# Loading and splitting the weights of two experts in the last stage instead of in the second front

### Which function is being tuned?

```python
def _moe(xf, gate_w, w1, w2, w3):        # layer 1
    top_w, top_i = _gate(xf, gate_w)     # softmax, top 6 of 32
    ...                                  # rows sorted by expert, at most 512 each
    h = silu(einsum('ecd,edi->eci', xb, w1)) * einsum('ecd,edi->eci', xb, w3)
    ob = einsum('eci,eid->ecd', h, w2)
    ...                                  # weighted sum back to the rows
shared = silu(xf @ sw1) * (xf @ sw3) @ sw2
x = x + L0_ffn(L0_cond(x, fside, fside, ...))
x = x + L1_ffn(L1_cond(x, fside, fside, ...))
```

### What was edited?

Pieces 43 to 50 (experts 2 and 3) are no longer loaded and split in the second front, whose loads now stop at piece 42. The last stage begins its one piece per block in its first block and not in its fourth, and begins it with piece 43. The low half of these eight pieces is made by VectorE and not by GpSimd, and the high half by one ScalarE pass and not by two. All later pieces keep their engines; in a given block the last stage works on a piece five places earlier in the list.

```diff
     for m, e in enumerate([32, 33] + list(range(32))):
         for c in range(4):
-            pool = 2 <= m < SLOTS1
+            pool = 2 <= m < 4
...
         if j == 28:
-            yield from loads(2, 51)
+            yield from loads(2, 43)
...
         if 1 <= s < 3:
             yield from splits(1)
-        yield from loads(2, 51)
+        yield from loads(2, 43)
...
-        if j >= 3:
-            ready = 63 + 4 * ((j - 5) // 4) if j >= 5 else 59
-            yield from weights(1, min(ready, len(PIECES)))
+        ready = 63 + 4 * ((j - 5) // 4) if j >= 5 else 59
+        yield from weights(1, min(ready, len(PIECES)))
```

### What did one profiled run look like?

The page is one execution under the profiler, slowest core; times in us unless marked ns, Lnnn a source line. Parts: engine busy times, 40 slices in busy tenths (PEclk is TensorE's granted clock), DMA queues, the critical chain, the costliest instruction groups (busy, mean ns, idle before and its releaser), DMA issues.

```text
span 1555.3 us, 23674 instructions
## 1 busy us (share of the span) xinstructions
PE 1326.5 (85%) x8228; PEld 807.1 (52%) x8228; DVE 998.9 (64%) x1752; ACT 738.1 (47%) x1259; POOL 596.2 (38%) x462
## 2 busy tenths in 40 slices
PE   0046565599998599899899999999999999999997
PEld 0023252244444365566566666666666666666664
DVE  8999988979898568888644444444444444444422
ACT  3466664645544453342255444544445444454432
POOL 2243443453332344330134444444444444444443
PEclk9987866899999799999999999999999999999999
DMA  3557546688896576551258999899998889999864
GB/s 104 171 162 200 145 116 132 134 187 185 220 248 162 173 223 190 154 145 50 95 129 191 212 193 212 201 200 210 199 208 200 197 211 200 206 202 198 175 106 74
DMA packets 224178, 269.12 MB, mean 173 GB/s; under 512 B 148608, under 2 KB 148736, under 8 KB 223936
## 3 DMA queue, kind: packets, MB, share of 16 engines
q1 hardware_dynamic: 187408, 175.58, 44.0%
q0 software_dynamic: 36656, 92.03, 28.9%
HBM read 167.87 MB, written 70.32 MB: 153 GB/s over the span
## 4 chain that ended last, share of the span: by engine, by line
PE 70%; DVE 21%; issue 5%; ACT 2%; DMA 1%; POOL 0%; SPq 0%; POOLq 0%; DVEq 0%; ACTq 0%
PE psG L1832 40%; PE psO L1881 21%; DVE wkFD L1371 5%; PE psH L1849 3%; DVE wkFD L1353 2%; PE psX L1793 2%; DVE wkFN L1346 2%; DVE wkFD L1342 2%; DVE wkFN L1378 1%; DVE wkFN L1356 1%; DVE wkFD L1363 1%; DVE Wlo L1632 1%; DVE H L1651 1%; PE psX L1731 1%; PE psX L1720 1%
## 5 line engine op out<-in xcount | busy, mean ns | idle before, releaser
L1832 PE MATMUL psG<-Whi,XSp 128*128 128x352 f16 (+2 forms) x3000 | 669.4, 329 | 10.7 <-issue 10.4
L1832 PEld LDWEIGHTS psG<-Whi,XSp 128*128 128x128 f16 x3000 | 295.2, 99 | 209.4 <-issue 33.9
L1881 PE MATMUL psO<-Whi,HS 128*128 128x512 f16 (+1 forms) x1180 | 389.2, 382 | 0.5 <-DVE OB L1671 0.5
L1832 PE MATMUL psG<-Wlo,XSp 128*128 128x352 f16 (+2 forms) x1500 | 387.9, 329 | 0.0
L1072 POOL DMA_INDIRECT out<-OB,posb x128 | 202.7, 1584 | 412.0 <-ACT OB L1279 412.0
L1632 DVE SCALAR_TENSOR_TENSOR Wlo<-ST,Whi 128x1088 f16<-128x1088 f32 (+1 forms) x116 | 149.7, 1291 | 218.3 <-ACT Whi L1225 212.5
L1651 DVE SCALAR_TENSOR_TENSOR H<-H,psG 128x352 f32<-128x352 f32 (+1 forms) x215 | 105.4, 490 | 232.7 <-ACT H L1244 227.2
L1881 PE MATMUL psO<-Wlo,HS 128*128 128x512 f16 (+1 forms) x590 | 225.7, 382 | 0.0
L1244 ACT ACTIVATE H<-psG 128x352 f32<-128x352 f32 (+1 forms) x215 | 95.2, 443 | 237.8 <-PE psG L1832 235.9
L1832 PEld LDWEIGHTS psG<-Wlo,XSp 128*128 128x128 f16 x1500 | 149.1, 99 | 93.2 <-issue 6.6
L1881 PEld LDWEIGHTS psO<-Whi,HS 128*128 128x128 f16 x1180 | 116.8, 99 | 117.4 <-issue 4.1
(11 more groups left out here) (219 smaller groups left out, 1549.4 us busy)
## 6 DMA issues: line engine op xcount, KB each, us to landing
ST<-W SPq DMA_DIRECT2D x130, 544.0 KB
ST<-W SPq DMA_DIRECT2D x23, 512.0 KB
slots<-OB SPq DMA_DIRECT2D x39, 256.0 KB
wkK<-fT SPq DMA_DIRECT2D x32, 256.0 KB
xrows<-XG SPq DMA_DIRECT2D x20, 256.0 KB, 3.7
y0rows<-x SPq DMA_DIRECT2D x8, 512.0 KB, 5.2
y0rows<-OB POOLq DMA_DIRECT2D x16, 256.0 KB, 4.4
out<-OB SPq DMA_DIRECT2D x16, 256.0 KB
```

The lines of the kernel that those rows point to most:

```text
L1832: op = M.matmul(o, hx[:, x, q * P:q * P + P], w(half_, off + c, nn), start=first, stop=last)
L1881: op = M.matmul(psO[bank(o)][:, :], hs(n)[:, x, q * P:q * P + P], columns[n](half_, off0 + q * 512, 512), start=(q == 0 and x == 0 and hal ...
```

### What were the times without the change?

| | |
|---|---|
| time, median of 3 | 1557.64 us (1557.06 to 1558.87) |
| time of the profiled execution / its span | 1557.21 us / 1555.3 us |
| busy over the span: PE, DVE, ACT, POOL | 1326.5, 998.9, 738.1, 596.2 us |
| chain that ended last: PE, DVE, issue | 70%, 21%, 5% of the span |
| second front, 653 to 666 us (13 us): PE, DVE, ACT, POOL busy; granted clock | 10.37, 11.71, 4.58, 4.58 us; 0.87 |
| second front, 640 to 653 us (13 us): the same | 12.67, 11.23, 5.41, 5.08 us; 1.00 |
| last stage, 1020 to 1100 us (80 us): PE, DVE, ACT, POOL busy; granted clock | 80.00, 37.24, 39.71, 33.78 us; 1.00 |
| high half of a 128x1088 piece, ACT L1225 / second pass of pool pieces, ACT L1229 | 1099 ns / 1048 ns |
| low half of a piece: POOL L1026 / DVE L1632 | 2187 ns / 1291 ns |

### Did it help?

The kernel needs nearly the same time, 0.30% less.

The kernel after takes 1552.92 us (median of 9 runs, 1550.17 to 1554.56), the kernel before, run beside it, 1557.06 us (9 runs, 1555.46 to 1559.95): a ratio of 0.9970, with a 95% interval of 0.9960 to 0.9979, or about 4 us. Its profiled execution has a span of 1551.1 us.

The account below looks back on a forecast made before the run. TensorE bounds the last stage; in the second front it is nearly full but stops where VectorE is late. 4.8 us back, 1 to 2 from the clock, less 0 to 2 at the head: about 5 us less, 1552.5 us (1549 to 1556.5).

Parts of the forecast that it names:

- 4.8 us back at three stops of the front: Second front, without eight GpSimd subtractions: 2.07 us, 1.47 us and most of 1.31 us back at TensorE's stops.
- 1 to 2 us from the clock: Second front, stretch after the first stop: a shorter stop may keep up the granted clock of 0.87, giving 1 to 2 us.
- 0 to 2 us lost at the head of the last stage: Start of last stage: ScalarE must wait for the first weight load before copying the rows; 0 to 2 us allowed.
- 2.07 and 1.47 us back at two stops of 2.41 us: Second front, products at 648.87 and 703.00 us: without GpSimd's subtractions they return 2.07 and 1.47 us.
- Most of a stop of 1.31 us before the position matmuls: Second front, before 636.83 us: most of 1.31 us back, where a double split of ScalarE and GpSimd stood in the way.
- Eight more splits in the last stage cost nothing: Last stage: splits of about 1.1 us on ScalarE and 1.3 us on VectorE fit idle time; nothing counted.
- The way to a slower kernel: Last stage: late first load makes ScalarE hold back first blocks by 8 us or more, 1561 us; chance of slower 0.05.
- VectorE crawl while GpSimd works: Second front: VectorE slows while GpSimd makes a low half; the product takes 2.36 and 1.76 us, alone 0.29 us.

### Why was the prediction right, and where it was not?

The main cause: in the second front GpSimd's subtractions held up VectorE, and TensorE then stood waiting for VectorE. With the eight subtractions cut to one column, and everything else left in the front, the kernel took 1552.84 us beside 1558.49 of before; the whole change took 1552.92 beside 1557.06. In that kernel and after the change, the VectorE product of scores and mask that had taken 2.36 and 1.76 us beside a subtraction takes 0.29 us.

The forecast was 1552.5 us: 4.8 us back at three stops of the front, 1 to 2 us from the clock, 0 to 2 us lost at the head of the last stage. Point by point:

- *2.07 and 1.47 us back at two stops of 2.41 us, where VectorE's product of the router's scores and mask had waited for GpSimd.* The two stretches that end with these stops are shorter by 2.05 and 1.47 us. VectorE had no idle time between the product (at 648.87 and 703.00 us) and the copy of the logits that TensorE waited for (at 655.91 and 709.44 us), so that every microsecond there was TensorE's.
- *Most of a stop of 1.31 us before the position matmuls.* The 4.8 us count nearly all of it. Its stretch is shorter by 0.87 us, and by 0.64 us with the eight subtractions cut alone; the stop itself went to 0.62 us. TensorE waits there for two reductions of VectorE, to the mask and over it, and for the short addition behind them (`macc`), and starts 0.1 us after that addition in every trace. GpSimd held up the addition, 0.80 us before and 0.17 after, and hardly the reduction to the mask, 1.53 and 1.48 us.
- *Another 1 to 2 us from a granted clock of 0.87 after a stop.* This term was mis-sized: nothing of it is left in the stretch. With the stop cut to 0.35 us, a run of 24 gate and up matmuls took 3.58 us at a granted clock of 1.00, and not 5.26 us as before, but the next stop grew from 0.22 to 1.49 us, because VectorE sets the pace there and a faster TensorE only waits longer for it. With the eight subtractions cut and all else left in place, the matmuls took 3.58 us too, that next stop 1.90 us, and the stretch 9.64 us, exactly as before. The 9.22 us after the change, 0.42 us less, are by the trace ScalarE's doing: its cast for VectorE's next product no longer stands behind two passes over a piece.
- *Eight more splits in the last stage cost nothing, and its head loses 0 to 2 us.* From the row indices to the end it takes 796.26 us, 796.58 before. The first split began with ScalarE's activation just before it and no wait for the load, and TensorE was busy for 18.26 of its first 20 us in both kernels. With the pieces moved but GpSimd still making the low halves, the kernel took 1553.48 us: in that stage neither engine's extra work shows.
- *The way to a slower kernel, a first load that lands so late that ScalarE holds back the first blocks,* did not come about, for the same reason.

The front is 5.01 us shorter in the trace: 2.05, 1.47, 0.87 and 0.42 us in the stretches named, 0.22 us at one more stop, which the forecast left out, and 0.02 us lost elsewhere. That the forecast's sum of about 5 us fits so well is in part luck, as the errors of two terms nearly cancel: the clock gave nothing where 1 to 2 us were counted, and the head of the last stage lost nothing where 0 to 2 us were. Two parts of the change are not of equal weight. Moving the pieces brings the gain, on either engine. Giving them to VectorE while they stay in the front costs about 5 us (1563.39 beside 1558.49 us), which fits a sum by which VectorE then does 10.3 us of splits in place of stalls of which only about 4 us had reached TensorE.

The Trainium skill's page "SBUF — State Buffer", section "Who interferes with whom", calls the port pair that VectorE shares with GpSimd an exclusive lock and says: "Issue order, not op shape, decides who blocks." The trace agrees: the product that began after the subtraction ended 0.14 and 0.15 us after the subtraction's end. The forecast had VectorE crawl while GpSimd works; it stands still until GpSimd is done, and not at all in the reduction to the mask, one of which took 1.49 us within a subtraction (1.48 us alone).

### What carries over to other kernels?

An engine with little to do isn't free to take work from a busy one if the two get in each other's way: look for instructions of the busy engine whose duration differs from that of the same instruction elsewhere, and see what ran beside them. Move such side work to a stage where the busy engine of the pair has slack; which of the two then does it hardly matters. And count a stall as gain only where it reaches the engine that sets the pace.

### What was not expected of the hardware?

The granted clock fell after one stop of TensorE and not after another of the same length, and this cost next to nothing. The chain of waits from 601 us in the kernel after (start us, length us, what):

```profile
601.01 2.41 issue
603.42 1.09 PE psX L1719 x4
604.51 0.43 PE psO L1764 x4
604.94 4.40 PE psG L1831 x24
...
610.70 1.94 PE psO L1880 x9
612.64 0.45 PE psX L1719 x4
```

The same chain in the kernel with the pieces moved but kept on GpSimd:

```profile
598.64 2.43 issue
601.07 0.63 PE psX L1719 x4
601.70 0.22 PE psO L1764 x4
601.92 3.58 PE psG L1831 x24
...
606.86 1.94 PE psO L1880 x9
608.80 1.31 issue
```

After a stop of 2.41 us the 24 matmuls took 4.40 us, with a granted clock of 0.83 over the 10 us from 603, between the two levels of 1.2 GHz (0.5) and 2.4 GHz (1.0); after one of 2.43 us they took 3.58 us, at 1.00. But the second kernel then stops for 1.31 us where the first goes on, and from the transposes after the stop to the position matmuls 34 us later both take 33.67 us. Where these matmuls took longer still, a little was lost: in the kernel before they took 5.19 us, and TensorE began its next transposes, with no stop before them, 9.25 us after the first ones, where these two kernels took 9.06 and 9.04 us. A lower clock on an engine that must wait for another one soon is given back by a shorter wait, as far as there is a wait to shorten, and so was not worth here the microsecond or two that the prediction had counted.
